# Three-way bf16 split by word halves, a copy moved between engines, nine extra matmuls and new instruction orders

**Profile.** How to read it: one execution, slowest core, us unless ns; L and a number is a source line. 1 busy time by engine, 2 the same in 40 slices (tenths; PEclk the granted TensorE clock), 3 DMA queues, 4 the chain that set the end, 5 groups by cost and what they waited for, 6 DMA issues and landing times.

```text
span 118.1 us, 3834 instructions; the slowest of 8 cores (115.2 to 118.1 us)
## 1 busy us (share of the span) xinstructions
PE 99.0 (84%) x1195; PEld 66.3 (56%) x1195; DVE 71.8 (61%) x206; ACT 72.6 (62%) x189; POOL 44.4 (38%) x108
## 2 busy tenths in 40 slices
PE   4999949789899699898598879999979999969431
PEld 1556506375657387475366447666646666759220
DVE  4593798996537427851574677798847996110311
ACT  1322597689862635436359666846788989995230
POOL 7700050259632733645323784327032432224000
PEclk9999999999999958999999999999999999999965
DMA  1837998600000000226242124302600000000000
GB/s 38 204 101 169 215 174 162 103 24 0 6 3 6 0 0 14 52 76 136 64 133 75 33 57 126 88 18 62 160 27 6 0 28 6 0 0 6 22 0 22
DMA packets 6815, 7.13 MB, mean 60 GB/s; under 512 B 3851, under 2 KB 5259, under 8 KB 6796
## 3 DMA queue, kind: packets, MB, share of 16 engines
q1 hardware_dynamic: 6506, 6.64, 23.8%
q10 hardware_dynamic: 290, 0.24, 1.0%
HBM read 4.53 MB, written 1.05 MB: 47 GB/s over the span
## 4 chain that ended last, share of the span: by engine, by line
PE 58%; issue 12%; DVE 8%; ACT 7%; DMA 7%; SPq 2%; POOL 2%; DVEq 1%; ACTq 0%; POOLq 0%
PE ps L1180 9%; PE ps L1163 8%; PE ps L1132 6%; PE ps L879 5%; PE ps L1128 5%; DMA qs<-scratch 4%; DMA scratch<-parts 3%; ACT probs_ring L836 2%; PE ps L1091 2%; PE ps L961 2%; PE ps L1093 1%; POOL rstd L582 1%; PE ps L1198 1%; ACT squares L695 1%; PE ps L1204 1%
## 5 line engine op out<-in xcount | busy, mean ns | idle before, releaser
L1519 DVE TENSOR_REDUCE mrow<-ps 128x1 f32<-128x384 f32 (+3 forms) x44 | 26.0, 636 | 7.1 <-PE ps L1132 7.0
L836 ACT ACTIVATE probs_ring<-ps 128x512 f32<-128x512 f32 (+1 forms) x44 | 22.7, 561 | 2.8 <-PE ps L1163 2.6
L1163 PE MATMUL ps<-qs,ks 128*128 128x128 bf16 x160 | 15.0, 219 | 1.9 <-ACT probs_ring L836 1.6
L663 POOL TENSOR_SCALAR_AFFINE_SELECT probs_ring<-probs_ring 128x512 f32<-128x512 f32 x16 | 10.2, 644 | 15.1 <-ACT probs_ring L836 14.9
L1132 PE MATMUL ps<-ks,qs 128*128 128x128 bf16 (+3 forms) x64 | 15.4, 298 | 0.0
L1163 PEld LDWEIGHTS ps<-qs,ks 128*128 128x128 bf16 x160 | 10.7, 97 | 5.9 <-issue 4.9
L1128 PE MATMUL ps<-cbf 128*128 128x128 bf16 (+2 forms) x44 | 10.7, 243 | 2.8 <-DMA qs<-scratch 1.5
L1180 PE MATMUL ps<-probs_ring,va 128*32 128x128 f32 x320 | 11.3, 276 | 0.1
L879 PE MATMUL ps<-heat 128*128 128x512 bf16 x24 | 9.1, 503 | 1.5 <-POOL heat L533 1.5
L824 ACT ACTIVATE qs<-ps 32x512 bf16<-32x512 f32 x16 | 9.0, 586 | 2.0 <-PE ps L1142 1.8
L1180 PEld LDWEIGHTS ps<-probs_ring,va 128*32 128x32 f32 x320 | 8.1, 109 | 1.9 <-issue 1.3
(11 more groups left out here) (207 smaller groups left out, 209.3 us busy)
## 6 DMA issues: line engine op xcount, KB each, us to landing
ks<-scratch SPq DMA_DIRECT2D x12, 96.0 KB
qs<-scratch SPq DMA_DIRECT2D x4, 288.0 KB
qs<-zeros SPq DMA_DIRECT2D x1, 896.0 KB
scratch<-parts SPq DMA_DIRECT2D x24, 32.0 KB, 1.6
cs<-rope SPq DMA_DIRECT2D x2, 256.0 KB
ks<-head_rows SPq DMA_DIRECT2D x1, 512.0 KB
w<-weights SPq DMA_DIRECT2D x1, 384.0 KB, 3.1
ks<-zeros SPq DMA_DIRECT2D x1, 384.0 KB
```

What stands on the lines that cost most here:

```text
L663: pool.affine_select(diagonal, diagonal, [[0, 4], [1, P]], ALU.is_ge, 0.0, base=0, channel_multiplier=-1).then_inc(causal_ready, 1)
L836: act.activation(probs(c, n * m, m), ps[:, score_bank(c, n), 0:m * (c + 1) * P].rearrange("p (m n) -> p m n", m=m), ACT.Exp, scale=SCALE). ...
L1163: mm = pe.matmul(o[:, i, kt, :], ks[:, kt, h, :], qs[:, c, h, :], start=(i == 0 and kt == 0), stop=True, skip_group_check=True)
L1519: dve.tensor_reduce(mrow[:, c, h:h + m], ps[:, bank, 0:m * width].rearrange("p (m k) -> p m k", m=m), AX.X, ALU.max).then_inc(max_done, 1)
```

**Starting point.**

| what | before |
|---|---|
| time, median of 3 runs (lowest to highest) | 120.29 us (119.31 to 121.3) |
| the profiled execution: its own time, and span of its slowest core | 119.66 us, 118.1 us |
| busy PE, DVE, ACT, POOL in that span | 99.0, 71.8, 72.6, 44.4 us |
| chain that ended last, share by engine | PE 58%, issue 12%, DVE 8%, ACT 7%, DMA 7%, POOL 2% |
| granted clock of TensorE, last four of 40 slices (tenths) | 9, 9, 6, 5 |
| part made by ScalarE (L809) and by VectorE (L1498) | 418 and 416 ns |

**Task.**

```python
x = x + deltanet(layernorm(x), Wq, Wk, ...)          # gated linear attention, 8 heads of 16
x = x + layernorm(x) @ sign(weight).T
qkv = layernorm(x) @ qkv_w.T + qkv_b                 # softmax attention, 16 heads of 8
q, k = q * cos + rotate_half(q) * sin, k * cos + rotate_half(k) * sin
scores = where(causal, q @ k.T / sqrt(8), -big)
x = x + (softmax(scores) @ v) @ proj_w.T + proj_b
x = x + layernorm(x) @ sign(weight).T                # the "end" stage of the kernel
```

**Patch.** The three parts of q and k are cut differently: the first part is the upper 16 bits of each float32 word (a truncation, read in place as bf16 with a stride of two), and so is the second part, of the difference. In all four tiles ScalarE copies these halves out and VectorE makes the two differences, which no longer wait for ScalarE's copies; GpSimd makes none. The last tile's turned xk is copied from PSUM by VectorE instead of ScalarE. In the last tile's end, nine matmuls of 128x512 bf16 whose result nobody reads go into TensorE's program ahead of its waits. All four order strings are new.

```diff
--- before.py
+++ after.py
@@ -92,20 +92,20 @@
 
 
 PE_ORDER = (
-    "hhbhhhhhhhfhhhfkkhkuhhhhfhhhkhhhkfddfuddyskuyysdysmdmyykmdhmsyosomymoyodmskwoswoyowyywxxzxwxtzwaatwzaxxz"
-    "xxaxxvtzxxzaavvvtazeaxxvxaxeaxexvexaxeaxxvtxxvxaxeaxaxaaatxeavxxaxeaxaxaeaxaxaxeaxxaxtvxaxaaxaxavaaatvva"
-    "eaaaeaeaaaevvveeeeee"
+    "hhhhhhhhbhfhhhhhfkkkhfhhuhhhhkufkddfddyskysyuyhmsdmdskhmyymyhosmoymsoyodmdkwowoysowyywxxzxzwxtwatazwxxax"
+    "zxxaxvtvxxaazvvzaetvxexazxaxeaxxeaaxexvxxvtxvxxaaexaxaxeaxaetavaxaxxaexaxaxaexxaaxvtxaxxaaxaxaxavvtaaaev"
+    "eaaaeaaaeaavvveeeeee"
 )
 ACT_ORDER = (
-    "nvsskskkskkkkspssupsyskbkymsmsmmmyommooossomowowoywwoowwzwxxzaxwxzzwazwzaazxxaaexxaaeaaeeaaxeaxaaaaxxeaa"
-    "aaaaeaeaaaaxzxaaaaaaaxeaxaaaeaaaaaeeeeee"
+    "nsvsskskkkkkskpssupsyskbkmymssmmmymomooommsmooswowoyowwowwzwxzxxwxwzaazazaxzxzaaexxzzaeaaaeezaawxexaaaae"
+    "aaxxaaaeeaaaaaaxaxaaaaaexxaaaeaaaaaaaaeeeee"
 )
 DVE_ORDER = (
-    "ncncccccgcgcgcgkgcgkgggggkuuqqgsusqqysysysmymyqqymssosommymoyymssqqwsoowyywyxxxxzwwzxxzxxxxxxzzzexxexxzx"
-    "exxxexxxxxxexxexxxexxxxxxexxxxxxxeeeeeeee"
+    "ncncccccgcgcggccggkgggkugugkuqqgssqqyyysssmmsqqymyyssoommymsomyyqqswoooswoywyyxxxxzwwzwwxxxxzxxxxzezezxx"
+    "zxxexxxxexxxxxexexxxexxxxxxxexxxxxxxxeeeeeeeee"
 )
 POOL_ORDER = (
-    "bnpbbpbsnuussmvmmsmosoososwowowtttzwtwzwazttzaaattaaaettattaaeattattaaaae"
+    "ubpbubvnsbnspsmmmsosooswswwtmtttzoaazattzattaawzeattaattaeattattaaaae"
 )
 
 
@@ -458,18 +458,12 @@
 
             return 3 * n
 
-        def residues_aside(c):
-
-            return 0 < c < C - 1
-
-        def residue(engine, c, n):
-
-            if n == 0:
-                engine.tensor_tensor(roped_qk[:, c % 2, :, 0, :], qkf[:, c, :, :], parts[:, c, 0, :, :],
-                                     ALU.subtract).then_inc(res_ready[c], 1)
-            else:
-                engine.tensor_tensor(parts[:, c, 2, :, :], roped_qk[:, c % 2, :, 0, :], parts[:, c, 1, :, :],
-                                     ALU.subtract).then_inc(part_ready[c], 1)
+        def upper(ap):
+
+            return ap.bitcast(BF16).rearrange("p n (t k) -> p n t k", k=2)[:, :, :, 1]
+
+        def rest(c):
+            return roped_qk[:, c % 2, :, 0, :]
 
         def by_head(engine, cp, n):
 
@@ -506,7 +500,10 @@
 
 
                 for n in range(PARTS):
-                    sp.wait_ge(part_ready[c], n + 1)
+                    if n < 2:
+                        sp.wait_ge(part_ready[c], n + 1)
+                    else:
+                        sp.wait_ge(res_ready[c], 2)
                     sp.dma_start(k_parts[c, :, n], parts[:, c, n, 1, :]).then_inc(k_spilled[n], 16)
                     sp.dma_start(q_parts[c, :, n], parts[:, c, n, 0, :]).then_inc(q_spilled[c], 16)
 
@@ -597,10 +594,6 @@
                 yield
                 pool.wait_ge(made[c], X2_MADE)
                 pool.tensor_tensor(xk[:, c, :], x2[:, c, :], vec[:, VEC_PROJ:VEC_PROJ + D], ALU.add).then_inc(xk_ready[c], 1)
-                for n in range(2 if residues_aside(c) else 0):
-                    yield
-                    pool.wait_ge(part_ready[c], n + 1)
-                    residue(pool, c, n)
 
             def maxima_rows(c):
 
@@ -803,13 +796,12 @@
                         yield
                         act.wait_ge(made[c], X1_MADE)
                         square(c, 2, x1)
-                if residues_aside(c):
-                    yield
-                    act.wait_ge(made[c], QK_MADE)
-                    act.activation(parts[:, c, 0, :, :], qkf[:, c, :, :], ACT.Copy).then_inc(part_ready[c], 1)
-                    yield
-                    act.wait_ge(res_ready[c], 1)
-                    act.activation(parts[:, c, 1, :, :], roped_qk[:, c % 2, :, 0, :], ACT.Copy).then_inc(part_ready[c], 1)
+                yield
+                act.wait_ge(made[c], QK_MADE)
+                act.activation(parts[:, c, 0, :, :], upper(qkf[:, c, :, :]), ACT.Copy).then_inc(part_ready[c], 1)
+                yield
+                act.wait_ge(res_ready[c], 1)
+                act.activation(parts[:, c, 1, :, :], upper(rest(c)), ACT.Copy).then_inc(part_ready[c], 1)
                 yield
                 act.wait_ge(product_ps[c], V_PRODUCT)
                 act.wait_ge(va_cleared, 2)
@@ -850,9 +842,10 @@
                 square(c, 4, xk)
                 if c == LAST:
                     logs(c, 4, 1.0 / D ** 3)
-                yield
-                act.wait_ge(xkt_ps, c + 1)
-                act.activation(xkT[:, c, :], quarter(bank, 2), ACT.Copy).then_inc(xkt_ready, 1)
+                if c < LAST:
+                    yield
+                    act.wait_ge(xkt_ps, c + 1)
+                    act.activation(xkT[:, c, :], quarter(bank, 2), ACT.Copy).then_inc(xkt_ready, 1)
 
             interleave(ACT_ORDER, v=over(spread_vectors, 0), n=over(norm, 0), u=over(setup, 0), b=over(bias_row, 0), s=over(front, 0), k=over(features, 0), p=over(before_block, 0),
                        y=over(outputs, *range(C)), **mid_rows(mid), x=over(maxima, *range(C)), a=over(attn, *range(C)),
@@ -1183,23 +1176,35 @@
                                            skip_group_check=True, tile_position=(0, q))
                     mm.then_inc(pv_ps, 1)
 
+            def warm(c, n):
+
+                for _ in range(n if c == LAST else 0):
+                    pe.matmul(ps[:, BK_E[0], :], heat[:, 0:P], heat[:, :], start=True, stop=True)
+
             def end(c):
                 bank = PV_BANKS[c]
                 yield
+                if c == LAST:
+                    pe.wait_ge(max_done, maxima_before(C - 1, 1) + MAX_GROUPS[C - 1])
+                warm(c, 1)
                 pe.wait_ge(ot_ready, c + 1)
                 for cc in range(2):
                     mm = pe.transpose(quarter(bank, 2 + cc), oT[:, c, cc, :], ident)
                 mm.then_inc(ctx_ps, 1)
                 yield
+                warm(c, 2)
                 pe.wait_ge(ctx_ready, c + 1)
                 pe.transpose(quarter(bank, 0), ctxt[:, c, :], ident).then_inc(ct_ps, 1)
                 yield
+                warm(c, 2)
                 pe.wait_ge(ct_ready, c + 1)
                 pe.matmul(quarter(bank, 1), cT[:, c, :], w[:, W_PROJ:W_PROJ + D], start=True, stop=True).then_inc(proj_ps, 1)
                 yield
+                warm(c, 2)
                 pe.wait_ge(xk_full, c + 1)
                 pe.transpose(quarter(bank, 2), xk[:, c, :], ident).then_inc(xkt_ps, 1)
                 yield
+                warm(c, 2)
                 pe.wait_ge(xkt_ready, c + 1)
                 pe.matmul(quarter(bank, 3), xkT[:, c, :], sgn[:, :], start=True, stop=True).then_inc(ffn_attn, 1)
 
@@ -1484,7 +1489,8 @@
                 dve.wait_ge(product_ps[c], QK_PRODUCT)
                 if c >= 2:
 
-                    dve.wait_ge(part_ready[c - 2], PARTS)
+                    dve.wait_ge(part_ready[c - 2], 2)
+                    dve.wait_ge(res_ready[c - 2], 2)
                 dve.wait_ge(tables_in, 32)
                 dve.tensor_tensor(roped_qk[:, c % 2, :, :, :], ps[:, bank, :].rearrange("p (n r t) -> p n r t", n=2, r=2),
                                   cs[:, :, c * P:(c + 1) * P].unsqueeze(1).broadcast_to([P, 2, 2, P]),
@@ -1493,19 +1499,12 @@
                 dve.wait_ge(made[c], ROPED_MADE)
                 dve.tensor_tensor(qkf[:, c, :, :], roped_qk[:, c % 2, :, 0, :], roped_qk[:, c % 2, :, 1, :],
                                   ALU.add).then_inc(made[c], 1)
-                if not residues_aside(c):
-                    plain, turn = roped_qk[:, c % 2, :, 0, :], roped_qk[:, c % 2, :, 1, :]
-                    dve.tensor_tensor(parts[:, c, 0, :, :], plain, turn, ALU.add).then_inc(part_ready[c], 1)
-                    yield
-                    dve.wait_ge(made[c], QK_MADE)
-                    dve.wait_ge(part_ready[c], 1)
-                    residue(dve, c, 0)
-                    dve.tensor_tensor(parts[:, c, 1, :, :], qkf[:, c, :, :], parts[:, c, 0, :, :],
-                                      ALU.subtract).then_inc(part_ready[c], 1)
-                    yield
-                    dve.wait_ge(res_ready[c], 1)
-                    dve.wait_ge(part_ready[c], 2)
-                    residue(dve, c, 1)
+                yield
+                dve.wait_ge(made[c], QK_MADE)
+                dve.tensor_tensor(rest(c), qkf[:, c, :, :], upper(qkf[:, c, :, :]), ALU.subtract).then_inc(res_ready[c], 1)
+                yield
+                dve.wait_ge(res_ready[c], 1)
+                dve.tensor_tensor(parts[:, c, 2, :, :], rest(c), upper(rest(c)), ALU.subtract).then_inc(res_ready[c], 1)
 
             def maxima(c):
                 m = GROUP[c]
@@ -1539,6 +1538,10 @@
                 dve.wait_ge(xk_ready[c], 1)
                 dve.scalar_tensor_tensor(xk[:, c, :], quarter(bank, 1), 1.0, xk[:, c, :], ALU.mult, ALU.add,
                                          accum_out=totals[:, c, 4:5]).then_inc(xk_full, 1)
+                if c == LAST:
+                    yield
```

(2 more changed lines are left out.)

**Outcome.** Change in run time: +2.1%.

The changed kernel takes 122.23 us (median of 4 runs, 121.54 to 123.67) against 119.97 us of the kernel before (4 runs): a ratio of 1.0209 with a 95% interval of 1.0106 to 1.0312. It is slower, by 2.3 us of the medians; as the interval reaches from 1.1% to 3.1%, it is not shown on which side of 2%. The profiled execution took 122.48 us, with spans of 116.0 to 120.9 us on its cores (before: 115.2 to 118.1 us).

A forecast was written before the change was run, and what follows sets the result against it. A chain across all engines bounds it to about 57 us, nearly gapless TensorE from about 68 to 109 us, one serial chain the last 9 us. Sum: 120.3 - 0.9 (last chain) - 0.5 (new orders) = 118.9 us, range 117.0 to 120.9.

The forecast's parts named there:

- the term for the new order strings: All four engines' new instruction orders: a gain of 0.5 us, called the least certain term, since they also touch the chain before 45 us.
- The last end: Last 9 us, a serial chain of small steps: VectorE's copy at once and idle matmuls start the last VectorE step 0.9 us earlier.
- a product that stays near 0.45 us: Product L1204 in the last chain: idle matmuls should keep the clock up and hold it near 0.45 us instead of 0.78 us.
- The parts: Cutting q and k in tiles 0 to 3: parts perhaps 1 us earlier in tiles 1 and 2; net about zero.
- SyncE's issue of about 0.9 us for each pair of stores: Tile 0: issuing the stores sends the third pair out at 48.3 us, whoever makes the part.
- TensorE's wait of 1.5 us for the operands of tile 0: TensorE's one wait for operands, 1.5 us, stays; tile 3's last part comes earlier than 78.4 us, with no wait either.
- The way to the other side that was named: New orders put a waiting step ahead of one on the chain: 2 to 3 us lost, about 122 us; slower given 0.09.

**Why the prediction was wrong.**

The prediction was 118.9 us, 1.4 us faster, with a chance of 0.09 for slower by over 2%. The kernel became 2.1% slower (122.23 us against 119.97 us; the interval is 1.1% to 3.1%). The step that failed is the term for the new order strings: it took them for a gain of 0.5 us without costing them. They cost about 2.5 us: with all the new work in place and the orders of before, the kernel took 119.76 us (ratio to before 0.9999, 0.9944 to 1.0054).

**Main cause: the new place of the heat matmuls.** The new order of TensorE's program puts eight of these matmuls, which are there for the clock alone, ahead of the products that spread the vectors, and then one and five, instead of two ahead, seven behind and three more. With them, TensorE's clock rises from 1.2 to 2.4 GHz only at about 16 us on four of the eight cores; on three it rises by 5.5 us, falls back by 8.6 us and is up again at about 15 us, and on the eighth it does likewise but is up again by 12 us; before, it was up by 11.5 us on all cores. At the lower level the product of the values takes 2.06 us instead of 1.14 us and that of the queries 1.91 us instead of 1.02 us, and two more heats stand ahead of the product of the gates. On the median core the first parts leave at 47.2 us instead of 45.0 us. Putting the heats back into the changed kernel, and nothing else, gave 119.31 us (ratio to before 1.0016, 0.9977 to 1.0056); moving only the heats in the kernel before gave 121.96 us (ratio 1.0219, 1.0153 to 1.0285). In the latter run the four cores whose clock was up by 12 us had their first stores at 44.3 to 45.5 us, as in the kernel before, and the four at the lower level up to 16 us at 47.1 to 47.6 us. The one move is needed for the whole loss and enough for it.

**It is the slowest core that counts.** With the new place of the heats the rise differs from core to core of one execution: in a run that shared the new front, it came by 5 us on one core, whose span was 114.1 us, and at 16 us on two others, with 119.7 and 120.2 us. In the kernel before, all cores rose between about 8.5 and 11.5 us. A front that is better on its best core is worse on 8 cores when its worst one has become worse. The Trainium skill, "TensorE: Matmul & The Clock Gate", Part 1: The HAM clock gate, says that the monitor behind the gate works in a free-running window that does not start afresh with the kernel, and that the rise therefore varies by 500 ns either way. That it varies agrees with the cores here; the range does not hold in this mixed front, where the rise comes at 5 to 16 us, and no run shows the window itself.

**The last end: right.** The prediction took 0.9 us from it, for VectorE copying the turned xk ahead of ScalarE's root and for a product that stays near 0.45 us. Measured: 5.41 us instead of 6.28 us from the last product with the values to the last VectorE step, the product at 0.47 us. The idle matmuls delayed no step: the last product's weights are loaded 0.11 us after VectorE's copy ends (117.81 to 117.92 us), as they were 0.12 us after ScalarE's copy before. With this part alone the kernel took 117.6 us (ratio 0.982, 0.973 to 0.991); 0.9 us of that gain lies in the last stage.

**The parts: right for tile 0, too low for tile 3, and the gain was spent.** The prediction said that SyncE's issue of about 0.9 us for each pair of stores, and not the arithmetic, sets tile 0. From the first to the third pair it is 2.4 us on the slowest core of both kernels (45.9 to 48.3 us before, 47.5 to 49.9 us after). It also said that TensorE's wait of 1.5 us for the operands of tile 0 stays and that tile 3 has none. That missed: on the slowest core the wait for tile 0 is 0.7 us, and there is one of 1.4 us for tile 3, whose load is issued at 84.6 us and landed at 90.3 us. On that core attention takes 28.3 us, on the others 27.2 to 27.7 us. For the parts of tile 3 it put nothing: the time from the rotation of tile 3 to the issue of its last load fell from 9.4 to 8.1 us. This depends on the order as well: with all orders of before and the new parts it was 10.4 us, since VectorE's second difference came 5 us after the first.

**The middle: a second loss, not foreseen.** The rotation of q and k of tile 3 comes 2.4 us later, counted from the first store of parts (29.0 instead of 26.6 us). It is the new orders again: with the orders of before, and all the new work in place, it was 26.4 us. Most of it arises between the rotations of tile 2 and tile 3, 12.2 us apart instead of 10.0 us. On the seven cores with a dip of the granted clock between 66 and 72 us the stage is 28.9 to 29.1 us, on the one without it 28.4 us, so the dip is about 0.6 us of it. For the rest I supposed the four steps around x2 of tile 3 (a square behind two exponentials, a root behind two masks, VectorE's step behind four maxima instead of two). Moving these ahead brought tile 3's normalized x2 only 0.5 us closer to the first store, left the stage at 29.0 us and made the kernel slower (ratio 1.0115 against 1.0016 without the move), so that is refuted, and which steps hold tile 3 back stays open. With the heats put back, this loss of 2.0 us, 0.6 us in attention and the gains of 1.3 us and 0.8 us come to 0.5 us, and the front is 0.3 us ahead of that of before; that kernel measured 0.2 us more than before (ratio 1.0016).

**The way to the other side that was named** (GpSimd's turned weights at the head of its program, or ScalarE's new copies ahead of exponentials) had the right time, about 122 us, by luck: the loss came by another mechanism. With both of these still in their new places, and only the heats put back, the front was as fast as before (first store at 44.7 us instead of 45.0 us) and the kernel took 119.31 us. Whether the place of ScalarE's copies has a share in the late rotation of tile 3 is not shown.

**What to carry to other kernels.**

Matmuls that are there to raise the clock can be part of the critical path of a short kernel: here their place among small products decided whether the clock was up by 11.5 us or, on most cores, only at 15 to 16 us, and a new order of instructions must be read for them first. On several cores, read the front of every core, not only of the slowest: a time that depends on when the clock rises is paid by the worst core. And cost a new order stage by stage, by the starts of a few marks on all cores; a gain in one stage (here 1.3 us for the parts) can be spent by a mark that comes later in the stage before.

**What the runs showed of the hardware.**

The granted clock that the profile shows can be wrong at the start of a span. The next view is the busy time by stretch of core 1 of the changed kernel (stretch, length, then PE, PEld, DVE, ACT, POOL with counts, clock, DMA share, GB/s):

```profile
8.00:11.00 3.00, 3.00 (x11) 1.75 (x10) 2.71 (x10) 1.09 (x2) 0.00 (x0) 1.00 0.73 182
11.00:13.00 2.00, 2.00 (x11) 2.00 (x10) 0.18 (x2) 0.00 (x0) 0.00 (x0) 1.00 0.83 218
```

and the same for core 2:

```profile
8.00:11.00 3.00, 3.00 (x13) 2.35 (x12) 1.68 (x7) 0.82 (x2) 0.00 (x0) 0.50 0.53 145
11.00:13.00 2.00, 2.00 (x9) 1.97 (x10) 1.91 (x7) 0.51 (x2) 0.00 (x0) 0.50 0.64 190
```

Core 2, whose clock had risen and fallen again, reads 0.50; core 1, whose clock had not yet risen, reads 1.00; and both take 1.6 us from the first to the last start of the products of the values. On core 1 this line of the chain of waits shows 427 ns for each heat of 512 columns, which is 1.2 GHz:

```profile
9.01 2.13 PE ps L872 x5
```

So the time of a matmul of known size is the measure. The Trainium skill, "TensorE: Matmul & The Clock Gate", Part 1: The HAM clock gate, gives 426.7 ns from start to start for 512 columns at the lower level, and warns that the records of the gate are not reliable on trn2; the trace agrees with both. A busy TensorE was no sign of a risen clock either: on core 1 it was busy without a gap from 1.5 to 16 us and stayed at 1.2 GHz.
